# Two attentions, a dynamic filter block and gated scans: scores of the first attention accumulate in PSUM by key differences

### Which function is being tuned?

```python
# layer 0: attention over n = 96*96 = 9216 positions, 64 channels
theta_x = conv1x1(x, theta_w, theta_b)        # queries, (b, n, 64)
phi_x   = conv1x1(x, phi_w, phi_b)            # keys,    (b, 64, n)
g_x     = conv1x1(x, g_w, g_b)                # values,  (b, n, 64)
f = einsum('bnc,bcm->bnm', theta_x, phi_x)
y = einsum('bnm,bmc->bnc', softmax(f, axis=-1), g_x)
x = batchnorm(conv1x1(y, w_w, w_b)) + x
# layer 1: 3x3 filter made from x per pixel and channel, leaky ReLU, 1x9 convolution, + x
# layer 2: a second attention over the 9216 positions, with 8-channel queries and keys
# layer 3: group norm, sigmoid gate, gated scans along width and height, + x
```

### What was edited?

KH and KL are the keys' two float16 parts. They are now followed by DH and DL, the float16 parts of the difference between a tile of keys and the tile two pairs before it (FRESH = 2). ScalarE keeps the float32 keys as K32, and GpSimd makes DH and DL from them, chunk by chunk of 512 columns. For pairs 0 and 1 of a chunk the scores are computed as before, with all four products; for the other 34 pairs the three products of DH and DL are accumulated onto the scores of pair p - 2 that still lie in the same PSUM place, and the shift product is left out, as it is in them already. VectorE makes KL only for the first two tiles.

```diff
--- before.py
+++ after.py
@@ -51,6 +51,8 @@
 GCOL_LAST = 430
 
 AHEAD = 8
+
+FRESH = 2
 
 
 FOLD_AT, DENOMINATOR_AT, KEEP_AT, RECIPROCAL_AT, OUT_AT, FINISH_AT = 4, (7, 4), (11, 7), (7, 4), (13, 9), 17
@@ -304,7 +306,8 @@
         V = arena[:, 0:HN]
         VX = V.rearrange("p (t k) -> p t k", k=VT)
         keys = arena[:, HN:3 * HN].bitcast(F16)
-        KH, KL = (keys[:, i * HN:(i + 1) * HN] for i in range(2))
+        KH, KL, DH, DL = (keys[:, i * HN:(i + 1) * HN] for i in range(4))
+        K32 = arena[:, 3 * HN:4 * HN]
 
         QA = sb("QA", [P, QBUF, QC], F16)
         QB = sb("QB", [P, QBUF, QC], F16)
@@ -326,6 +329,7 @@
             return par[:, PLACE[name]:PLACE[name] + WIDTH[name]]
 
         conv_weights = par[:, PLACE["cv0"]:PLACE["cv0"] + KW * P]
+        diff32 = [dsum[:, :], osb[:, :]]
         probs_all = probs[:, :, :].rearrange("p a b -> p (a b)")
         ident, group8, centre, tapmask, tapbatch, lane_of, swt, cw1t, cb1b, cb2n, vb0, vb2 = (
             block_of(n) for n in ("ident", "group8", "centre", "tapmask", "tapbatch", "lane_of", "swt", "cw1t", "cb1b", "cb2n",
@@ -416,6 +420,7 @@
         bn_sd = sem("bn_sd")
         k_ps, q_ps, v_ps = sem("k_ps"), sem("q_ps"), sem("v_ps")
         k_hi, q_hi = sem("k_hi"), sem("q_hi")
+        k_32, diff_32, diff_hi, diff_ready = sem("k_32"), sem("diff_32"), sem("diff_hi"), sem("diff_ready")
         q_ready = sem("q_ready")
         proj_taken = sem("proj_taken")
         max_ready = [sem(f"max_ready{b}") for b in range(len(RING))]
@@ -515,11 +520,26 @@
                 pool.wait_ge(zeroed, 2 + i)
             pool.memset(swb[:, :], 0.0).then_inc(zeroed, 1)
             pool.memset(cfw[:, :], 0.0).then_inc(zeroed, 1)
+            pool.sem_inc(acc_g, SLOTS)
+
+            def key_differences(ch):
+
+
+                lo, hi, buf = max(ch * QC, FRESH * KT), (ch + 1) * QC, diff32[ch % 2][:, 0:min(QC, (ch + 1) * QC - FRESH * KT)]
+                pool.wait_ge(k_32, ch + 1)
+                wait(pool, diff_ready, ch - 1)
+                pool.tensor_tensor(buf, K32[:, lo:hi], K32[:, lo - FRESH * KT:hi - FRESH * KT], ALU.subtract).then_inc(diff_32, 1)
+                pool.wait_ge(diff_32, ch + 1)
+                pool.tensor_copy(DH[:, lo:hi], buf).then_inc(diff_hi, 1)
+                pool.wait_ge(diff_hi, ch + 1)
+                pool.tensor_tensor(DL[:, lo:hi], buf, DH[:, lo:hi], ALU.subtract).then_inc(diff_ready, 1)
+
+            for ch in range(NCH):
+                key_differences(ch)
             pool.memset(xpad[:, 0, :], 0.0).then_inc(l1_zero, 1)
             pool.memset(xpad[:, HH + 1, :], 0.0).then_inc(l1_zero, 1)
             pool.memset(xpad[:, 1:HH + 1, 0:1], 0.0).then_inc(l1_zero, 1)
             pool.memset(xpad[:, 1:HH + 1, W + 1:W + 2], 0.0).then_inc(l1_zero, 1)
-            pool.sem_inc(acc_g, SLOTS)
 
             def add_sums(cg, p):
 
@@ -644,10 +664,10 @@
                     act.wait_ge(k_ps, idx + 1)
                     kh, bank = KH[:, at(ch * QC, QC)], ps[:, 3 * j, :]
                     if att == 0:
-                        ins = act.activation(kh, bank, ACT.Identity, bias=col("k0"))
+                        act.activation(kh, bank, ACT.Identity, bias=col("k0")).then_inc(k_hi, 1)
+                        act.activation(K32[:, at(ch * QC, QC)], bank, ACT.Identity, bias=col("k0")).then_inc(k_32, 1)
                     else:
-                        ins = act.activation(kh, bank, ACT.Identity, bias=col("k2_lo"), scale=col("k_lo"))
-                    ins.then_inc(k_hi, 1)
+                        act.activation(kh, bank, ACT.Identity, bias=col("k2_lo"), scale=col("k_lo")).then_inc(k_hi, 1)
 
                 for ch in range(NCH):
                     chunk(ch, ch % 2)
@@ -1039,12 +1059,17 @@
 
                     pe.wait_ge(probs_ready, cg * PAIRS + p + 1)
                     tile = at(p * KT, KT)
-                    products = ((KH[:, tile], QA[:, cg % QBUF, :]), (KL[:, tile], QA[:, cg % QBUF, :]),
-                                (KH[:, tile], QB[:, cg % QBUF, :]), (KS, QS[:, cg % HV, :]))
+                    if cg == 0 and p >= FRESH:
+                        pe.wait_ge(diff_ready, p * KT // QC + 1)
+                    hi, lo = (KH, KL) if p < FRESH else (DH, DL)
+                    products = [(hi[:, tile], QA[:, cg % QBUF, :]), (lo[:, tile], QA[:, cg % QBUF, :]),
+                                (hi[:, tile], QB[:, cg % QBUF, :])]
+                    if p < FRESH:
+                        products.append((KS, QS[:, cg % HV, :]))
                     for n, (keys, queries) in enumerate(products):
                         for t in range(2):
-                            mm = pe.matmul(ps[:, 2 * (p % 2) + t, :], keys[side(t), :], queries[side(t), :],
-                                           start=n == 0, stop=n == 3)
+                            mm = pe.matmul(ps[:, 2 * (p % FRESH) + t, :], keys[side(t), :], queries[side(t), :],
+                                           start=p < FRESH and n == 0, stop=n == len(products) - 1, skip_group_check=p >= FRESH)
                     mm.then_inc(scores_ready, 1)
 
                 def denominators(cg):
@@ -1344,7 +1369,10 @@
                     dve.wait_ge(k_hi, idx + 1)
                     here = at(ch * QC, QC)
                     if att == 0:
-                        low(KL[:, here], ps[:, 3 * j, :], "k0", KH[:, here], 0, P)
+                        dve.wait_ge(k_32, idx + 1)
+                        if ch == 0:
+                            fresh = slice(0, FRESH * KT)
+                            low(KL[:, fresh], ps[:, 3 * j, fresh], "k0", KH[:, fresh], 0, P)
                     else:
                         low(KH[:, here], ps[:, 3 * j, :], "k2", KH[:, here], 0, P)
                     dve.wait_ge(v_ps, idx + 3)
```

### What did one profiled run look like?

How to read it: one execution, slowest core, us unless ns; L and a number is a source line. 1 busy time by engine, 2 the same in 40 slices (tenths; PEclk the granted TensorE clock), 3 DMA queues, 4 the chain that set the end, 5 groups by cost and what they waited for, 6 DMA issues and landing times. The chain is left out here.

```text
span 2806.0 us, 43490 instructions; the slowest of 8 cores (2802.7 to 2806.0 us)
## 1 busy us (share of the span) xinstructions
PE 2656.8 (95%) x16619; PEld 856.0 (31%) x16619; DVE 2324.8 (83%) x3712; ACT 1516.5 (54%) x1710; POOL 1137.5 (41%) x766
## 2 busy tenths in 40 slices
PE   6999999999999999999996878999999999999997
PEld 2333333333333333333333531222222222222224
DVE  6898999999999989989987967888888888888852
ACT  4444444444444444444462335666666666666674
POOL 0577777777777777777784710000000000000000
PEclk7999999999999999999997978999999999999997
DMA  1000000000000000000000000000000000000000
GB/s 54 1 1 1 1 1 1 1 1 1 1 1 1 1 1 1 1 1 1 1 2 1 1 0 0 1 1 1 1 1 1 1 1 1 1 1 1 1 1 9
DMA packets 1537, 7.19 MB, mean 3 GB/s; under 512 B 304, under 2 KB 816, under 8 KB 1200
## 3 DMA queue, kind: packets, MB, share of 16 engines
q1 hardware_dynamic: 1040, 3.00, 0.4%
q10 hardware_dynamic: 288, 1.40, 0.2%
HBM read 3.76 MB, written 0.59 MB: 2 GB/s over the span
## 5 line engine op out<-in xcount | busy, mean ns | idle before, releaser
L1441 DVE TENSOR_REDUCE mxp<-ps 128x1 f32<-128x512 f32 x2448 | 1572.5, 685 | 287.8 <-PE ps L1000 256.6
L685 ACT ACTIVATE probs<-ps 128x1024 f32<-128x1024 f32 x1296 | 1293.6, 1023 | 949.1 <-PE ps L1046 618.8
L1010 PE MATMUL ps<-probs,arena 128*64 128x512 f32 x5184 | 1327.7, 612 | 4.5 <-ACT osb L666 4.5
L539 POOL TENSOR_TENSOR acc<-acc,probs 128x592 f32<-128x592 f32 (+1 forms) x288 | 425.3, 1477 | 310.1 <-ACT probs L685 306.5
L1000 PE MATMUL ps<-arena,QA 64*128 64x512 f16 x2448 | 499.1, 380 | 40.2 <-DVE mxp L1441 15.2
L539 POOL TENSOR_TENSOR acc_odd<-acc_odd,probs 128x592 f32<-128x592 f32 (+1 forms) x288 | 504.7, 1753 | 6.5 <-ACT probs L685 5.8
L558 POOL TENSOR_TENSOR X<-X,tmp 64x512 f32<-64x512 f32 x34 | 47.5, 1397 | 1075.1 <-ACT tmp L705 1073.8
L1426 DVE TENSOR_TENSOR acc<-acc,probs 128x432 f32<-128x432 f32 (+1 forms) x612 | 476.9, 779 | 5.5 <-ACT probs L685 1.9
L1010 PEld LDWEIGHTS ps<-probs,arena 128*64 128x64 f32 x5184 | 286.2, 135 | 578.6 <-issue 549.6
L1046 PE MATMUL ps<-QA,arena 64*128 64x512 f16 x2592 | 407.5, 377 | 0.0
L1046 PE MATMUL ps<-QB,arena 64*128 64x512 f16 x1296 | 262.5, 377 | 0.0
(11 more groups left out here) (179 smaller groups left out, 1143.1 us busy)
## 6 DMA issues: line engine op xcount, KB each, us to landing
X<-image SPq DMA_DIRECT2D x3, 768.0 KB, 13.0
par<-params ACTq DMA_DIRECT2D x1, 1136.5 KB, 13.2
out_dram<-arena SPq DMA_DIRECT2D x4, 144.0 KB, 2.0
par<-params ACTq DMA_DIRECT2D x1, 235.0 KB, 7.3
arena<-X SPq DMA_DIRECT2D x2, 24.0 KB, 2.4
```

The costliest lines, as they stand in the source:

```text
L539: pool.tensor_tensor(sums, probs[:, (n - 2) % SLOTS, cols_here] if p < 4 else sums, probs[:, n % SLOTS, cols_here], ALU.add).then_inc(acc_ ...
L685: act.activation(probs[:, n % SLOTS, :], S[n % 2], ACT.Exp).then_inc(probs_ready, 1)
L1010: mm = pe.matmul(OB[side(t), :], VX[:, 2 * p + t, :], probs[:, (cg * PAIRS + p) % SLOTS, t * QC:(t + 1) * QC], start=p == 0, stop=p == PAI ...
L1441: dve.tensor_reduce(mxp[:, cg % 2, qt, at(HV * kc + e, 1)], bank_of("max", cg, v, e), AX.X, ALU.max).then_inc(max_taken[b], 1)
```

### What were the times without the change?

| what | us |
|---|---|
| median of three runs | 2809.66 |
| the profiled execution, its own time | 2807.82 |
| its span, slowest core (5) | 2806.0 |
| spans of all eight cores | 2802.7 to 2806.0 |
| granted TensorE clock of the cores, mean | 0.97 |
| TensorE busy | 2656.8 |
| VectorE busy | 2324.8 |
| ScalarE busy | 1516.5 |
| GpSimd busy | 1137.5 |
| GpSimd busy in the first 80 us | 4.43 |
| busy in 1900 to 2700 us (second attention): TensorE, VectorE | 787.16, 653.44 |

### What happened to the run time?

Faster: a run takes 1.3% less time than it did.

| what | us |
|---|---|
| changed kernel, median of four runs | 2775.12 |
| kernel before, median of four runs | 2837.49 |
| ratio of the changed kernel to the kernel before | 0.9867, 95% interval 0.9824 to 0.991 |
| changed kernel, the runs behind the ratio | 2763.74 to 2777.49 |
| the profiled execution: time, span of the slowest core (3) | 2772.76, 2771.0 |

The ratio leaves out executions in which cores ran clearly longer at a lower clock (3049.04 us of the changed kernel; 3140.22 and 2865.33 us of the kernel before), which the medians mix in, so only the ratio should be read. The changed kernel is faster by 1.3%, which is the case "within 2%" that had a chance of 0.12; 2715 us were forecast, with 2685 to 2760 us as the range.

A forecast was written before the change was run, and what follows sets the result against it. TensorE was taken to bound the first attention, with VectorE close behind and level after the change. From 2809.7 us, 97 us of gain were subtracted and 2 us added for the start: about 2715 us, range 2685 to 2760 us.

The forecast's parts named there:

- within 2%: Whole kernel: the outcome of a time within 2% of the kernel before; chance 0.12, against 0.86 faster and 0.02 slower.
- TensorE sets the pace: First attention: TensorE is busy 296.1 of 300 us, hardly waits for VectorE, and ScalarE's idle time is nearly all waiting for scores.
- A removed product is worth 0.22 us, or 0.21 us a pair on average: First attention: the shift product, two matmuls side by side, occupies 0.22 us and goes from 34 of 36 pairs.
- The 27 passes: Start: GpSimd passes of 512 columns, some 35 us on an engine idle for nearly all of the first 80 us.
- 2 us were allowed for the start: Start: 2 us added for nine more ScalarE passes, eight or nine fewer VectorE passes and 27 GpSimd passes.
- The two engines end up level, 2.02 us a pair: First attention: TensorE at 1.96 and VectorE at 1.97 us a pair, coupled by three banks, give 2.02 us, 0.15 us less.
- more overlap with GpSimd: First attention: it may stretch VectorE's additions of 0.74 us; no separate size was given.
- TensorE alone: First attention: without VectorE's limit TensorE could go at 1.96 us a pair, which would save 135 us.
- the strongest way to the other side: First attention: uneven maxima and the short ring hold VectorE at 2.12 us a pair, saving 32 us, time 2778 us; no separate chance.
- the full clock of the profile before: First attention: rates were taken from TensorE's 300 us window at full clock; no case with a lower clock was given.
- the 97 us that the sum had for the gain: First attention: 0.15 us less a pair over 648 pairs, about 97 us saved.

### Why was the prediction wrong?

**The main cause.** The change saves what it was forecast to save wherever TensorE's granted clock stays at 1.00. When it was first timed the clock did not: on the slowest core it was 0.81 for 496 of the first attention's 1368 us, and that gave back about 78 us. The same program, run again later, kept 1.00 throughout the first attention and took 2695.36 us, a ratio to the kernel before of 0.960, against 0.987 in the first timing. The spans of the slowest cores differ by 2771.0 - 2693.5 = 77.5 us, and the first attention alone by 1367.6 - 1287.6 = 80.0 us. So the loss sits in the first attention, whose clock is the difference between the two profiles. For the same stretch, with TensorE busy for the same 293.87 us, they show

```profile
600.00:900.00 300.00, 293.87 (x1874) 96.87 (x1872) 274.56 (x446) 149.85 (x166) 226.06 (x143) 0.94 0.00 1
```

in the first timing (core 3; the last but two is the granted clock, the first number in brackets the matmuls), and

```profile
600.00:900.00 300.00, 293.87 (x1990) 100.12 (x1990) 284.81 (x472) 157.42 (x176) 241.91 (x151) 1.00 0.00 1
```

in the later run (core 6). The cores of the first timing say the same among themselves, within one execution: with 258 us at 0.81 the first attention took 1332.4 us (core 7), with 454 us 1360.2 us (core 0), with 496 us 1367.6 us (core 3). Against the 1287.6 us with none, each microsecond at 0.81 cost 0.16 to 0.17 us.

**TensorE sets the pace: right.** In both profiles of the changed kernel it is busy 293.9 of 300 us, and the exponentials' idle time is nearly all a wait for its scores. This is also why the clock mattered at once: an engine that sets the pace passes on a slower stretch nearly in full: 0.16 to 0.17 us of the 0.19 that a clock of 0.81 withholds from each microsecond. On the slowest core the clock's mean was 0.93 to 0.94 there, and a pair took 1367.6 / 647 = 2.11 us instead of 1287.6 / 647 = 1.99 us, a ratio of 0.94.

**A removed product is worth 0.22 us, or 0.21 us a pair on average: right.** With a product of zeros put back in its place the kernel took 2809.58 us, ratio 1.0003 to the kernel before. With VectorE relieved, its additions cut from 432 to 128 columns, a pair took 1.97 us against 2.17 us before the change, 0.20 us less. The kernel before, with another product (keys with the queries' lower part) left out instead of the shift, took 2696.36 us. It does not matter which one goes, and the key differences, made on GpSimd in the first 41 us, and the accumulation in PSUM cost nothing that can be seen. The 27 passes kept GpSimd busy for 27 us, where 35 us had been reckoned. The first exponential ends at 72.7 us against 72.2 us before on the slowest cores, a difference smaller than that between the cores of one execution (71.2 to 73.4 us); 2 us were allowed for the start.

**The two engines end up level, 2.02 us a pair: right in kind, a little too cautious.** At full clock it is 1.99 us from first to last exponential, and VectorE is busy 95%. Its additions did not stretch by more overlap with GpSimd, they went from 738 to 695 ns. TensorE alone was put at 1.96 us; with the shortened additions a pair took 1274.3 / 647 = 1.97 us and the kernel 2678.71 us. VectorE's nearness thus costs 13 of the 1288 us. The loss that was named as the strongest way to the other side, VectorE and its short ring at 2.12 us a pair, gave nearly the measured time (2778 us) for a reason that is not the one at work: a time that fits does not show its cause. VectorE waited for rough scores, that is for TensorE, more in the profile of the first timing (40.3 us in 600) than in the later one (23.9 us).

**The step that failed: that the full clock of the profile before would hold.** The forecast carried over the 1.00 of the kernel before, and its range, which ended at 2760 us, had no case with a lower clock. A mean clock of 0.93 in the first attention would have added, as an estimate, 0.07 x 1300, or some 90 us (80 us were measured), nearly as much as the 97 us that the sum had for the gain.

The Trainium skill, on its page "TensorE: Matmul & The Clock Gate", section "Seeing it yourself", tells of a peak-current limit that takes a die to 13/16 of the clock once three of its cores run dense matmuls. The 0.81 of the first timing agrees with 13/16 = 0.8125; but there the stretches came alike on two neighbouring cores, not on a whole die, with full clock between them. The same page would have this in every run on all cores; the measurements differ, as the same eight-core program had 1.00 throughout the first attention in the later profiles. The measurement decides: 0.81 is a possibility to be priced here, not the rule. That page also calls the limit dependent on the operands' data, which no run here shows.

**What stays open.** What brought the clock down is not settled. The chip of the first timing is not recorded, and the later runs were made on two chips; in their profiles the clock never fell to 0.81 in the first attention, except up to 184 us on two cores of one execution. So it is not shown that the load of the changed kernel did it, nor that the kernel before would have kept 1.00 at that place and hour. Its trace shows 1.00, but three of its four times were known before the changed kernel was timed; the fourth, 2865.33 us, is 2% longer, and the clocks of its cores are not on record. If the clock was low for both kernels there, the ratio of 0.987 compares unlike conditions, and 0.960 is the one to trust.

The kernel before can also lose its clock without any change. In 10 of its 32 later executions four cores or more had mean clocks below 0.96. In one of them, 2856.11 us, cores 4 to 7 had 0.950 to 0.953, close to the changed kernel in its first timing, while cores 0 to 3 kept 0.970 to 0.972 and spans of at most 2804.2 us. What sets the first timing apart is that all eight cores had 0.952 or less in all five executions on record. No trace of those low executions of the kernel before was kept, so it is open whether theirs is the same 0.81.

A changed kernel with real data on two cores only (2700.54 us), one with a product emptied of data (2699.45 and 2698.04 us) and one with a fourth product of full data (2809.88 us, ratio 0.9997) were meant to tell data from rate. In their profiles all had 1.00 in the first attention. So had the unaltered changed kernel beside the last two, and beside the first it was not run; so they cannot tell. Against a cause in the closer products of the first attention alone there is one sign: with VectorE's additions shortened, two cores of one execution had stretches at 0.81 late in the second attention, which the change does not touch, and two others had their first at 13 us, ahead of the first attention.

### What carries over to other kernels?

Where TensorE sets the pace of a kernel on all cores, forecast the time twice, at the clock of the trace and with part of the stage at the lower level seen here, 0.81, and give the second case a chance; compare spans and clocks core by core before looking for a wait. When a changed kernel gains less than its rows promise, run it again unaltered beside the first experiment: without that control, three experiments here looked like proofs of a theory of the clock and proved nothing about it. Two engines were level here at 95 and 98% busy, with three banks between them, and lost only 1% of the stage to each other (13 of 1288 us).

### What was not expected of the hardware?

The granted clock can show a level of 0.81 between its levels of 0.50 and 1.00 (1.2 and 2.4 GHz), here with TensorE as busy as at 1.00 before and after. Cores go in pairs in it: in the profile of the first timing, cores 0 and 1, 2 and 3, 4 and 5, 6 and 7 have 62, 65, 27 and 17 such stretches, each core as many as its neighbour, which makes the cores of one program differ by 34 us where they differed by 3.3 us. The same program took 2695 us without these stretches and 2772 us with them.

Further, accumulating a new product onto the scores that an exponential has just read, in place of starting the bank anew, had no measurable cost (ratio 1.0003, interval 0.999 to 1.0017, with the number of products kept equal). And an addition of 128 columns on VectorE takes 0.50 us where one of 432 columns takes 0.70 us, so that cutting it by 70% saved 29%.
